# A small transfer that reads a little of every adjacency block, ahead of half of the input

## The diff under test

ScalarE issues one more transfer, ahead of its half of x. It reads, from each of the 8 blocks, 16 elements (64 bytes) of each of the first 16 rows of the block's layout, 128 pieces in all, into a tile that nothing reads. Its semaphore is waited for by SyncE at the end of the program. In the code `adj_t` is the adjacency in memory, by block, partition, column block and row.

```diff
+        touch = sb("touch", [16, M, 16])
         x_in = sb("x_in", [P, M, F])
...
             sp.wait_ge(out_landed, 16 * M)
+            sp.wait_ge(touched, 16)
...
+            act.dma_start(touch[:, :, :], adj_t.rearrange("r p k i -> p r (k i)")[0:16, :, 0:16]).then_inc(touched, 16)
             act.dma_start(x_in[:, Q:M, :], x[:, Q:M, :]).then_inc(x_landed[1], 16)
             act.wait_ge(consts, 7)
```

More of the change, by code:

```diff
@@ L140, in build @@
         adj_half = [sem(f"adj_half{i}") for i in range(2)]
-        (w0_landed, w1_landed, bias_landed, out_landed, consts, ident_made, dve_step, w0_ready, w1_ready,
+        (touched, w0_landed, w1_landed, bias_landed, out_landed, consts, ident_made, dve_step, w0_ready, w1_ready,
          gram, gram_max, total, scaled, zeroed, at_hi, at_lo, at_lo_head, at_lo_last, zd_hi, zd_lo, diag_hi, diag_lo,
@@ L146, in build @@
          z_hi, z_lo, y_done, r_made, r0_done, xb_done, x2_done, hv_ps, hv_copied, xv_made,
-         result_made) = (sem(n) for n in """w0_landed w1_landed bias_landed out_landed consts ident_made dve_step w0_ready
+         result_made) = (sem(n) for n in """touched w0_landed w1_landed bias_landed out_landed consts ident_made dve_step w0_ready
          w1_ready gram gram_max total scaled zeroed at_hi at_lo at_lo_head at_lo_last zd_hi zd_lo diag_hi diag_lo
```

## The computation

```python
h = relu(layernorm(x));  x = x + L0(h, adj, Ws, bias)
h = relu(layernorm(x));  x = x + L1(h, adj, weight_1)

# L0: Chebyshev, L = -(dinv * A * dinv), A = adj without its diagonal, dinv = 1/sqrt(row sums)
out = Tx0 @ Ws[0] + Tx1 @ Ws[1] + Tx2 @ Ws[2] + bias    # Tx1 = L Tx0, Tx2 = 2 L Tx1 - Tx0
# L1: powers of adj
out = sum over k of (adj^k h) @ weight_1[k]             # k = 0..3, for two equal adjacencies
```

## The kernel as it stood

| what | value |
| --- | --- |
| time, median of 3 (lowest, highest) | 94.73 us (94.57, 96.85) |
| profiled execution: time | 95.12 us |
| profiled execution: span of the slowest core (core 4) | 93.4 us |
| spans of cores 0 to 7 | 92.9, 93.1, 93.2, 92.5, 93.4, 92.1, 92.3, 93.0 us |
| granted TensorE clock, mean | 0.999 to 1.000 |
| TensorE, VectorE, ScalarE busy | 92%, 61%, 43% of the span |
| bytes moved | 6.16 MB |

### One profiled run, no edit

How to read it: one execution, slowest core, us unless ns; L and a number is a source line. 1 busy time by engine, 2 the same in 40 slices (tenths; PEclk the granted TensorE clock), 3 DMA queues, 4 the chain that set the end, 5 groups by cost and what they waited for, 6 DMA issues and landing times.

```text
span 93.4 us, 3108 instructions; the slowest of 8 cores (92.1 to 93.4 us)
## 1 busy us (share of the span) xinstructions
PE 86.1 (92%) x1272; PEld 73.7 (79%) x1272; DVE 57.3 (61%) x228; ACT 40.0 (43%) x84; POOL 21.0 (23%) x52
## 2 busy tenths in 40 slices
PE   0798889899996999999999999999999999999990
PEld 0232456888873999999999849868999999999990
DVE  2006888999977956798989856413496095504211
ACT  4200298997745920164102279489264063300000
POOL 3000314447500399840002008124000000000000
PEclk9999999999999999999999999999999999999999
DMA  0929999981000000000000000000000000000331
GB/s 2 252 114 341 321 323 310 336 300 42 7 0 0 0 7 0 0 11 0 0 11 0 0 0 11 0 0 0 7 0 0 7 0 0 7 0 0 88 90 54
DMA packets 3326, 6.16 MB, mean 66 GB/s; under 512 B 368, under 2 KB 1648, under 8 KB 3312
## 3 DMA queue, kind: packets, MB, share of 16 engines
q1 hardware_dynamic: 3168, 5.70, 20.8%
q10 hardware_dynamic: 144, 0.26, 0.7%
HBM read 5.44 MB, written 0.52 MB: 64 GB/s over the span
## 4 chain that ended last, share of the span: by engine, by line
PE 70%; DVE 16%; DMA 8%; ACT 2%; issue 1%; DVEq 0%; ACTq 0%
DVE ATl L777 9%; PE psW L532 9%; PE psW L535 8%; PE psW L533 8%; DMA x_in<-in_x_dram 8%; PE psT L535 5%; PE psT L533 5%; PE psT L532 5%; PE psY L532 4%; PE psY L535 4%; PE psY L533 4%; DVE bn L706 2%; PE psY L547 2%; PE psW L409 2%; DVE gmax L760 2%; PE psY L553 1%
## 5 line engine op out<-in xcount | busy, mean ns | idle before, releaser
L532 PE MATMUL psW<-Zh,ATh 128*128 128x128 f16 x132 | 24.0, 219 | 0.0
L535 PE MATMUL psW<-Zl,ATh 128*128 128x128 f16 x132 | 24.0, 219 | 0.0
L533 PE MATMUL psW<-Zh,ATl 128*128 128x128 f16 x132 | 24.0, 219 | 0.0
L532 PEld LDWEIGHTS psW<-Zh,ATh 128*128 128x128 f16 x132 | 12.9, 98 | 0.1
L535 PEld LDWEIGHTS psW<-Zl,ATh 128*128 128x128 f16 x132 | 12.9, 98 | 0.1
L533 PEld LDWEIGHTS psW<-Zh,ATl 128*128 128x128 f16 x132 | 12.9, 98 | 0.0
L474 PE MATMUL psW<-idle_src,ident_bf 128*128 128x512 bf16 x30 | 10.1, 476 | 3.0 <-ACT ident_bf L346 3.0
L533 PE MATMUL psT<-Zh,ATl 128*128 128x128 f16 x72 | 12.5, 219 | 0.0
L535 PE MATMUL psT<-Zl,ATh 128*128 128x128 f16 x72 | 12.5, 219 | 0.0
L532 PE MATMUL psT<-Zh,ATh 128*128 128x128 f16 x72 | 12.5, 219 | 0.0
L777 DVE SCALAR_TENSOR_TENSOR ATl<-A,scale,ATh 128x640 f16<-128x640 f32 (+3 forms) x16 | 12.0, 758 | 0.0
(11 more groups left out here) (194 smaller groups left out, 207.6 us busy)
## 6 DMA issues: line engine op xcount, KB each, us to landing
A<-in_adj_dram SPq DMA_DIRECT2D x6, 512.0 KB, 10.5
A<-in_adj_dram SPq DMA_DIRECT2D x4, 256.0 KB, 12.8
out_dram<-result SPq DMA_DIRECT2D x8, 64.0 KB, 1.6
w_in<-in_L_gnn_weight_dram SPq DMA_DIRECT2D x1, 448.0 KB, 15.0
x_in<-in_x_dram ACTq DMA_DIRECT2D x1, 256.0 KB, 7.3
x_in<-in_x_dram SPq DMA_DIRECT2D x1, 256.0 KB, 7.1
w_in<-in_L_gnn_Ws_dram SPq DMA_DIRECT2D x1, 192.0 KB, 8.2
bias_b<-in_L_gnn_bias_dram SPq DMA_DIRECT2D x1, 64.0 KB, 14.7
```

The costliest lines, as they stand in the source:

```text
L532: nc.tensor.matmul(y_tile(p, t), h, z[:, k, :], start=first, stop=False)
L533: nc.tensor.matmul(y_tile(p, t), l, z[:, k, :], start=False, stop=False)
L535: last = nc.tensor.matmul(y_tile(p, t), h, zl[:, k, :], start=False, stop=(k == M - 1 and (p != 2 or t % 2 == 1)))
```

## Expected

The prediction took the kernel's start to be bound by its first loads, with about 1.7 us lost in a transfer gap. Of at most 1.4 us gain it took half: 94.73 - 0.7 = 94.0 us, range 92.9 to 95.1.

## Measured

Slower: a run takes 0.96% more time than it did.

The change makes the kernel slower: 95.84 us (median of 4 executions, 95.62 lowest) against 94.74 us before, a ratio of 1.0096 with a 95% interval of 1.0064 to 1.0127, which also holds the 1.0116 of the two medians. In the execution that was traced, one core (core 1, granted clock 0.982) was disturbed later on and took 97.0 us; the other seven are at 1.000, and what follows is read from core 4, the slowest core of the die without it (span 93.7 us), which is also the core of the rows of before.

A forecast was written before the change was run, and what follows sets the result against it.

The forecast's parts named there:

- The step that failed: On ScalarE's queue: the second half of x goes out 0.40 us later, covered by VectorE's 0.82 us on the first half.
- The gain: At the first loads: the touch pays the gap from about 1 us on, beside x; at most 1.4 us, half taken.
- the thin stretch of transfers: Where the stream goes from x to the adjacency: 0.69 + 1.00 = 1.7 us lost, if a price of first reading it.
- How much reaches the end: From the first block to the end: about 0.85 of a gain arrives, from cores 5 and 4, 1.3 us apart in span.
- The other side: Touch holds the second half of x in ScalarE's queue: about 95.4 us; only slower by over 2% got a chance, 0.06.
- its sum, 0.40 + 1.00 - 0.82 us: Second half of x in ScalarE's queue: 0.40 + 1.00 us late, with 0.82 us covered by VectorE's work.
- The part about the pieces' own cost: In the touch: the small pieces cost something themselves, counted with the held x toward about 95.4 us, no size alone.

## Afterwards

### Why the prediction was wrong

The forecast was 94.0 us, with 92.9 to 95.1 as its range. Measured were 95.84 us, a ratio of 1.0096 (1.0064 to 1.0127) to before: slower, and outside the range.

**The main cause.** The issue of the touch takes 0.41 us of ScalarE's program, and two things that the start of the kernel needs stand behind it and move back by 0.44 to 0.49 us.

One is ScalarE's own first work. Its table load starts at 1.72 us instead of 1.23, and so the 16 matmuls that only keep TensorE running, which need a matrix made by ScalarE, start at 3.47 us instead of 2.98; block 0's products stand behind them in TensorE's program. With the touch put behind the second half of x, so that x was as early as before, the kernel took 95.25 us, a ratio of 1.0055 (1.0034 to 1.0076): 0.52 us of loss with the 16 matmuls 0.50 us later. On all eight cores the first maximum then waited for the products, and on none did the products wait for block 0, which landed at 7.9 us on average against 8.3 before.

The other is the second half of x. It is issued 0.44 us later, at 1.24 us instead of 0.80, and so no longer ahead of the 512 KB of adjacency block 0, which SyncE issues at 1.24 us too. It then lands among the adjacency's packets: its statistics start 2.2 to 4.5 us behind those of the first half. Before, all of x had landed by 4.5 us on four of the eight cores; with the change no core has the second half before 6.9 us. VectorE's program takes all of x's statistics before the maximum of block 0. On core 3 of the change, where it started last, the products were done at 10.14 us, but the maximum stood behind x and started only at 11.22 us. The touch behind the second half of x holds ScalarE's own work back as long as the change does and differs from it in the order of the two issues alone: its four executions took 95.08 to 95.40 us, and the three of the change beside the traced one 95.62 to 95.85. So by the medians some 0.5 of the 1.10 us come with ScalarE's later start, and some 0.6 with the later x.

The touch itself is not needed for either. With no touch at all, and only the issue of that half held back until 1.32 us, just behind block 0's, the kernel took 95.38 us, a ratio of 1.0077 (1.0052 to 1.0102), and a touch of a single 64-byte piece gave 1.0077 too. Both hold back ScalarE's own work by 0.50 us and x as well, and their intervals overlap the change's. That the first share is the time in ScalarE's program, and not the touch's traffic, is read from the traces; no run takes the issue out of that program.

**The step that failed** is that the 0.40 us of the touch's issue would be covered, since VectorE is busy for 0.82 us with the first half's statistics. It is covered on neither way. For x, the step took a delay at the issue for the same delay at the landing, on the condition that both halves land together. On core 4 the two halves landed 7.1 and 7.3 us after issue before the change and their statistics ran as one group; with it, the first group starts at 6.94 us and the second at 9.19. The distance is 2.25 us where about 0.4 was allowed for. Two halves that land together have slack only as long as they travel together. And the delay of ScalarE's own work, 0.49 us for TensorE's first matmuls, was put at nothing: the sum has no term for it.

**The gain did not come.** The forecast took half of 1.4 us for the thin stretch of transfers between 4 and 6 us, on the condition that it is a price of first reading the adjacency. With the touch behind the second half of x, so that x was issued as before, the eight cores moved 661 KB on average from 3 to 6 us against 639 before, so touching the blocks did not fill the stretch. What makes it thin is left open. Nor could much have come of it. On core 1 of before the maximum stood at 10.02 us, against 10.40 on the slowest core, with all of x there by 4.3 us and block 0 landed at 7.6: it waited 3.50 us for the products, which stood behind the 16 matmuls. As these ran there, faster loads alone could have taken at most some 0.4 us off that execution (an estimate from the two maxima). The forecast also put the stretch between the start of the statistics (7.93 us) and that of the products (9.39 us); it lies ahead of both, while x was still under way.

**How much reaches the end** was put at 0.85 of a shift. Of a delay it is all: from block 0's maximum to the end of the span the slowest core took 83.0 us before and core 4 took 83.0 us after. Of a gain it is less. The 0.85 set the shift at 1.5 us, from the end of the products; the maxima of the two cores compared stand at 8.49 and 10.40 us, 1.91 us apart, as the slower one waited for x, and the 1.3 us between their spans are 0.68 of that.

**The other side**, as the prediction gave it, was that the touch waits at the head of ScalarE's queue and holds the second half of x, for 95.4 us. That is the right victim and the right queue, and the chance of it was set too low. But a touch that holds the queue is not needed for it, as the run with only a later issue shows, and its sum, 0.40 + 1.00 - 0.82 us, has no term for ScalarE's own work. The part about the pieces' own cost is not borne out: 128 more of them, 256 in all, gave 95.95 us, a ratio of 1.0135 (1.0091 to 1.0179), not to be told from the change, and with the same 128 pieces read from x instead of the adjacency the second half of x was as late (8.64 us on average against 8.46).

### What to carry to other kernels

Where two queues start the loads of a kernel, the order of the first issues over both of them is part of the schedule: a small transfer put ahead of a needed one is priced by what then gets ahead of that one, not by its bytes. Before an issue is moved back by some tenths of a microsecond, look at which large transfer of the other queue is issued in just that interval. Look also at what else the issuing engine has to do behind the issue: here ScalarE's table load and a small matrix, on which TensorE's whole program hung, moved back by 0.5 us, and so did the end of the kernel. And look at the first consumer's program order: here x's statistics stand ahead of block 0's maximum, so the later of x and block 0's products, on the latest core, sets the time.

### What the runs showed of the hardware

Hardly more than a tenth of a microsecond at the issue decided where the second half of x went: issued at 1.21 us, 0.03 us ahead of block 0, its statistics started at 6.94 us on average over the eight cores; issued at 1.32 us, behind block 0, at 8.21 us. In the runs that issued it together with block 0 or later, from 1.24 to 1.55 us, the means lie between 8.13 and 8.64 us and hardly rise with the issue. Each is one traced execution, and the times of the first two, 95.18 and 95.38 us, are hardly clear of each other. What between the issue and the first packet turns 0.11 us into 1.3 us, no record here shows.

Small pieces were cheap in a queue beside large ones: with 256 pieces of 64 bytes ahead of x, ScalarE's queue moved 181 packets (0.01 MB) in 1 us next to 55 (0.14 MB) of the other queue. And in the change the touch's 8 KB took 0.2 us longer to land than the 256 KB of the first half of x that another queue had issued at the same time, on each of the eight cores: 6.3 us against 6.1 on core 4, by the DMA issues of the change (KB each, median us to landing).

```profile
x_in<-in_x_dram SPq DMA_DIRECT2D x1, 256.0 KB, 6.1
x_in<-in_x_dram ACTq DMA_DIRECT2D x1, 256.0 KB, 7.9
...
touch<-in_adj_dram ACTq DMA_DIRECT2D x1, 8.0 KB, 6.3
```
